# Quantised attention: running sums in PSUM, multiplied in place by ratios of scales, and rotated queries and keys

**Profiler page.** The page is one execution under the profiler, slowest core; times in us unless marked ns, Lnnn a source line. Parts: engine busy times, 40 slices in busy tenths (PEclk is TensorE's granted clock), DMA queues, the critical chain, the costliest instruction groups (busy, mean ns, idle before and its releaser), DMA issues. The chain is left out here.

```text
span 468.4 us, 11246 instructions; the slowest of 8 cores (461.9 to 468.4 us)
## 1 busy us (share of the span) xinstructions
PE 394.9 (84%) x3932; PEld 338.0 (72%) x3932; DVE 364.2 (78%) x949; ACT 297.8 (64%) x958; POOL 256.4 (55%) x228
## 2 busy tenths in 40 slices
PE   3788994889996769968799997998998899759996
PEld 2756774856776769967698887887887796757665
DVE  1664537576659758898999999999987899848796
ACT  1132532445761159967679889789889898619462
POOL 0000002610432158988799887787898899813633
PEclk9799797979999789995798999999999999979999
DMA  6999934129993479999999999999999999998001
GB/s 174 324 327 325 331 128 137 46 50 303 324 329 118 155 245 269 338 340 333 300 335 336 329 313 334 331 319 312 319 308 334 332 321 306 342 342 283 0 1 45
DMA packets 37723, 122.24 MB, mean 261 GB/s; under 512 B 7442, under 2 KB 7954, under 8 KB 37412
## 3 DMA queue, kind: packets, MB, share of 16 engines
q1 hardware_dynamic: 34434, 120.45, 78.9%
q10 hardware_dynamic: 3234, 1.09, 1.1%
HBM read 120.99 MB, written 0.52 MB: 259 GB/s over the span
## 5 line engine op out<-in xcount | busy, mean ns | idle before, releaser
L1684 PE MATMUL g_bank<-g_low_XH,ring 128*128 128x128 f16 x768 | 99.9, 230 | 16.5 <-DVE g_low_acc L1417 14.3
L1417 DVE SCALAR_TENSOR_TENSOR g_low_acc<-g_bank,g_low_ST,g_low_acc 128x128 f32<-128x128 f32 x380 | 101.8, 337 | 7.1 <-PE g_bank L1685 5.9
L1685 PE MATMUL g_bank<-g_low_XL,ring 128*128 128x128 f16 x768 | 99.9, 230 | 0.0
L1684 PEld LDWEIGHTS g_bank<-g_low_XH,ring 128*128 128x128 fp8e4 x768 | 79.0, 103 | 21.4 <-issue 17.2
L1685 PEld LDWEIGHTS g_bank<-g_low_XL,ring 128*128 128x128 fp8e4 x768 | 79.5, 103 | 1.4 <-issue 1.3
L1368 POOL TENSOR_TENSOR g_low_acc<-g_low_acc,g_z 128x512 f32<-128x512 f32 (+1 forms) x54 | 67.2, 1245 | 10.1 <-ACT g_z L1576 4.0
L253 POOL TENSOR_TENSOR WL<-ring,WH 128x512 fp32r<-128x512 f32 x25 | 34.3, 1387 | 67.8 <-ACT WH L244 65.7
L1417 DVE SCALAR_TENSOR_TENSOR g_acc_o<-g_bank,g_low_STO,g_acc_o 128x128 f32<-128x128 f32 x248 | 66.2, 340 | 1.7 <-PE g_bank L1685 1.6
L1684 PE MATMUL g_bank<-g_CH,ring 128*128 128x128 f16 x512 | 60.8, 219 | 4.2 <-ACT g_z L1576 2.1
L1576 ACT ACTIVATE g_z<-g_bank,g_low_ST 128x128 f32<-128x128 f32 x204 | 57.9, 443 | 8.1 <-PE g_bank L1685 8.0
L1685 PE MATMUL g_bank<-g_low_CL,ring 128*128 128x128 f16 x512 | 60.7, 219 | 0.0
(11 more groups left out here) (326 smaller groups left out, 816.4 us busy)
## 6 DMA issues: line engine op xcount, KB each, us to landing
ring<-in_g_stream SPq DMA_DIRECT2D x160, 512.0 KB, 10.8
ring<-in_m_stream SPq DMA_DIRECT2D x26, 512.0 KB, 19.7
ring<-in_f_stream SPq DMA_DIRECT2D x24, 512.0 KB, 19.2
ring<-in_a_stream SPq DMA_DIRECT2D x8, 512.0 KB, 16.1
residual<-in_x SPq DMA_DIRECT2D x4, 256.0 KB, 6.3
early<-in_a_read SPq DMA_DIRECT2D x1, 1024.0 KB, 14.0
early<-in_m_read SPq DMA_DIRECT2D x1, 1024.0 KB, 8.8
early<-in_g_scale_rows SPq DMA_DIRECT2D x1, 768.0 KB, 6.3
```

Source lines behind the costliest of these rows:

```text
L1417: dve.scalar_tensor_tensor(out=dst, in0=src, scalar=scale, in1=dst, op0=ALU.mult, op1=ALU.add)\
L1684: pe.matmul(y, codes[:, c], high, start=True, stop=False)
L1685: mm = pe.matmul(y, codes[:, c], low, start=False, stop=True)
```

**Old kernel.**

- median of the timed runs: 478.79 us
- profiled execution, its own time: 470.19 us
- its span on the slowest core: 468.4 us
- TensorE, VectorE, ScalarE, GpSimd busy: 84%, 78%, 64%, 55% of the span
- spans of the 8 cores: 461.9 to 468.4 us, granted clock 0.931 to 0.945
- first and last weight product of the quantised stage: start at 161.7 us and 403.9 us of the span
- DMA: 122.24 MB, mean 261 GB/s
- DMAs of the quantised weights: 160 of 512 KB, 10.8 us from issue to landing
- DMAs of the FFN's weights: 24 of 512 KB, 19.2 us from issue to landing

**Reference program.**

```python
NH, NKV, HD = (32, 8, 128); GS = 128; ZERO = 8.0
def _dequant_matmul(x, qw, scales):
    w = (qw.astype(jnp.float32) - ZERO) * jnp.repeat(scales, GS, axis=0)
    return x @ w
q = _dequant_matmul(hidden_states, qw_q, scales_q).reshape(b, s, NH, HD).transpose(0, 2, 1, 3)
k = _dequant_matmul(hidden_states, qw_k, scales_k).reshape(b, s, NKV, HD).transpose(0, 2, 1, 3)
v = _dequant_matmul(hidden_states, qw_v, scales_v).reshape(b, s, NKV, HD).transpose(0, 2, 1, 3)
q = _apply_rope(q, cos, sin); k = _apply_rope(k, cos, sin)   # x*cos + rotate_half(x)*sin
...
scores = jnp.einsum('bhqd,bhkd->bhqk', q, k) / math.sqrt(HD)
...
ctx = jnp.einsum('bhqk,bhkd->bhqd', attn, v)
ctx = ctx.transpose(0, 2, 1, 3).reshape(b, s, NH * HD)
return _dequant_matmul(ctx, qw_o, scales_o)
```

**Change tried.** A running sum now stays in one PSUM bank. After the products of tile k have been added to it, the whole bank is multiplied in place by scale(k) / scale(k+1), and the products of the next tile accumulate on top; the last tile's multiplication is by its own scale. One engine does a whole tile, VectorE in one instruction or ScalarE in four; a small model in the kernel shares the tiles out. There are 16 such chains (12 of q, k, v with 16 tiles, 4 of the output columns with 32), six banks hold open ones, and the order of tiles in the stream interleaves them. The ratios of q, k and v are computed in the MLP stage, those of the output in the attention stage. GpSimd no longer sums tiles. Queries and keys are rotated in full, with the halves swapped by partition, and the scores take one product a head. Lines of the same code in other places, and lists of semaphores and buffers, are left out:

```diff
+CHAINS = [(m, i) for m, i in SETS if m != "o"] + [("o", n) for n in range(COLS)]
+QKV_CHAINS = len(CHAINS) - COLS
+CHAIN_BANKS = 6
+SETTLE = {"v": 4, "k": 12, "q": 9}
+BEGIN, APART = 10, 18
+SCORES, MAX, EXP, INVERT, NORMALISE, TURN, COPY, VALUES, HIGH, LOW, SUM, SUM_ADD = 0, 0, 5, 7, 10, 14, 16, 20, 23, 26, 33, 35
+CONTEXT = LOW + 2
+SHARES = (6, 6, 4, 4, 2, 2)
...
+def length(chain):
+    return NH if chain[0] == "o" else KD
+
+
+def bank_of(n):
+    return n % CHAIN_BANKS if n < QKV_CHAINS else n - QKV_CHAINS
+
+
+def tile_order():
+
+
+    order, done, credit, used = [], [0] * len(CHAINS), [0] * len(CHAINS), [-99] * len(CHAINS)
...
+    def open_(n, t):
+        if done[n] == length(CHAINS[n]):
+            return False
+        m, _ = CHAINS[n]
+        if done[n] == 0:
+            before = [x for x in range(n) if bank_of(x) == bank_of(n)]
+            if any(x not in last or t < last[x] + SETTLE[CHAINS[x][0]] for x in before):
+                return False
+        if m == "o":
+            i = done[n] // REP
+            return i < len(begins) and t >= begins[i] + CONTEXT
...
+        ready = [n for n in range(len(CHAINS)) if open_(n, t)]
+        for at, n in enumerate(ready[:len(SHARES)]):
+            credit[n] += SHARES[at]
+        for gap in (4, 3, 2, 1):
+            found = [n for n in ready[:len(SHARES)] if t - used[n] >= gap]
+            if found:
+                break
+        n = max(found, key=lambda n: (credit[n], -n))
...
+class Ratios:
...
+    def vector(self, eng, n):
+        self.begin(eng, n)
+        top = self.least[:, 0, :, :]
+        if n == 1:
+            step = eng.tensor_reduce(top, self.size, AXX, ALU.max)
+        elif n == 2:
+            step = eng.tensor_scalar(top, top, 2.0 ** -70, 2.0 ** -100, ALU.mult, ALU.max)
+        elif n == 4:
+            step = eng.tensor_tensor(self.ratios, self.size, self.every(0), ALU.is_lt)
+        else:
+            step = eng.reciprocal(self.size, self.ratios)
+        step.then_inc(self.done, 1)
...
+        if n == 3:
+            step = eng.tensor_scalar(self.least[:, 1, :, :], self.least[:, 0, :, :], 2.0, None, ALU.mult)
+        elif n == 5:
+            step = eng.tensor_tensor(self.ratios, self.ratios, self.every(1), ALU.mult)
+        elif n == 6:
+            step = eng.tensor_tensor(self.ratios, self.ratios, self.scales, ALU.add)
+        else:
+            part = self.ratios[:, :, :, 0:self.count - 1]
+            step = eng.tensor_tensor(part, part, self.size[:, :, :, 1:], ALU.mult)
...
+    RATIO_AT = {14: 0, 16: 1, 17: 2, 18: 3, 20: 4, 22: 5, 24: 6, 26: 7, 28: 8}
...
+        by_vector, count, scaled_count = [], {True: 0, False: 0}, []
+        for slot in range(G_TILES):
+            for vector, amount in asked.get(slot, ()):
+                work[vector] = max(work[vector], PACE * slot) + amount
+            ends = {vector: max(work[vector], PACE * slot) + (68 if vector else 113) for vector in (True, False)}
+            vector = ends[True] <= ends[False]
+            work[vector] = ends[vector]
+            by_vector.append(vector)
+            count[vector] += 1
+            scaled_count.append(count[vector])
...
+        def wait_settled(eng, chain):
+
+            m, i = chain
+            if m == "v":
+                wait_scaled(eng, chain, KD - 1)
             else:
...
+                eng.wait_ge(rope_mult, zero_order[chain] + 1)
+
+
+        def target(n, k):
+
+            m, i = CHAINS[n]
+            if k == length(CHAINS[n]) - 1 and m in "vo":
+                return (VF if m == "v" else OF)[i]
+            return None
...
-            def pair(n, k, p):
...
-                pool.tensor_tensor(dst, dst, src, ALU.add).then_inc(z_added, 1)
...
-            def merge(n):
...
-                pool.tensor_tensor(a[:, 2:4, :], a[:, 2:4, :], a[:, 4:6, :], ALU.add).then_inc(merged, 1)
...
+            def tile(t, n, k):
+                pass
 
             def add_turned(i):
-                pool.wait_ge(rope_mult, i + 1)
+                pool.wait_ge(rope_mult, zero_order["k", i] + 1)
                 dst = KT[:, 4 * i:4 * i + 4, :]
                 pool.tensor_tensor(dst, dst, turn[:, :, :], ALU.add).then_inc(k_rotated, 1)
 
-            items = [(after(n, MERGE), lambda n=n: merge(n)) for n in QKV]
-            items += [(after(K_SET[i], K_ADD), lambda i=i: add_turned(i)) for i in K_SET]
-            run(pool, pair, hooked(*items))
+            def rotate_q(i):
+                pool.wait_ge(rope_mult, zero_order["q", i] + 1)
+                dst = QC[i % len(QC)][:, :, :]
+                pool.tensor_tensor(dst, dst, QS[i % len(QS)][:, :, :], ALU.add).then_inc(q_rotated, 1)
+
+            items = [(after(("k", i), K_ADD), lambda i=i: add_turned(i)) for i in range(2)]
+            items += [(after(("q", i), K_ADD + 1), lambda i=i: rotate_q(i)) for i in range(NKV)]
...
-            def pair(n, k0, p):
...
-                        dve.scalar_tensor_tensor(out=dst, in0=src, scalar=scale, in1=dst, op0=ALU.mult, op1=ALU.add)\
...
+            def tile(t, n, k):
+                if not by_vector[t]:
+                    return
+                dve.wait_ge(st.codes_used, t + 1)
+                if n >= QKV_CHAINS and k == 0:
+                    dve.wait_ge(ratios.done, Ratios.STEPS)
+                if n < QKV_CHAINS:
+                    scales = MS[:, n, k, :]
+                else:
+                    scales = MO[:, n - QKV_CHAINS, :, k]
+                dst = target(n, k)
+                dve.tensor_tensor(blocks4(bank(n)[:, :]) if dst is None else dst[:, :, :], blocks4(bank(n)[:, :]),
+                                  scales.unsqueeze(2).broadcast_to([P, 4, P]), ALU.mult).then_inc(scaled[True], 1)
...
+            def rotate(chain):
+                m, i = chain
+                a = blocks4(bank(N_OF[chain])[:, :])
+                dve.wait_ge(zero_done, zero_order[chain] + 1)
                 if m == "q":
                     if i >= len(QC):
                         dve.wait_ge(scores_done, i - len(QC) + 1)
-                    dve.tensor_tensor(QC[i % len(QC)][:, :, :], a[:, 0:4, :], bc(rt[:, 0, :]), ALU.mult)
-                    dve.tensor_tensor(QS[i % len(QS)][:, :, :], a[:, 0:4, :], bc(rt[:, 1, :]), ALU.mult).then_inc(rope_mult, 1)
+                    dve.tensor_tensor(QC[i % len(QC)][:, :, :], a, bc(rt[:, 0, :]), ALU.mult)
+                    dve.tensor_tensor(QS[i % len(QS)][0:HALF, :, :], a[HALF:P], bc(rt[HALF:P, 1, :]), ALU.mult)
+                    dve.tensor_tensor(QS[i % len(QS)][HALF:P, :, :], a[0:HALF], bc(rt[0:HALF, 1, :]), ALU.mult)\
+                       .then_inc(rope_mult, 1)
...
-            def pair(n, k0, p):
...
-                        last = act.activation(dst, bank[:, (2 * e + j) * P:(2 * e + j + 1) * P], ACT.Copy, scale=scale)
...
+            def load_router():
+
+                act.wait_ge(zero_done, len(ended))
+                act.dma_start(env["early"][:, :, 0:AR], t["f_router"]).then_inc(env["router_loaded"], 16)
+
+            def tile(t, n, k):
+                if by_vector[t]:
+                    return
+                act.wait_ge(st.codes_used, t + 1)
+                if n >= QKV_CHAINS and k == 0:
+                    act.wait_ge(ratios.done, Ratios.STEPS)
+                dst = target(n, k)
+                for j in range(4):
+                    src = bank(n)[:, j * P:(j + 1) * P]
+                    scale = MS[:, n, k, j:j + 1] if n < QKV_CHAINS else MO[:, n - QKV_CHAINS, j, k:k + 1]
+                    last = act.activation(src if dst is None else dst[:, j, :], src, ACT.Copy, scale=scale)
+                last.then_inc(scaled[False], 1)
...
+            def tile(t, n, k):
+                chain = CHAINS[n]
+                if t % GROUP == 0:
+                    st.wait_loaded(pe, "g", t)
+                if k:
+                    wait_scaled(pe, chain, k - 1)
+                else:
+                    for before in [x for x in range(n) if bank_of(x) == bank_of(n)][-1:]:
+                        wait_settled(pe, CHAINS[before])
+                if chain[0] == "o":
+                    if k % REP == 0:
+                        pe.wait_ge(ctx_low, k // REP + 1)
+                    high, low = CH[k // REP][:, k % REP, :], CL[k // REP][:, k % REP, :]
+                else:
+                    if n == 0 and k % 4 == 0:
+                        pe.wait_ge(x_low, k // 4 + 1)
+                    elif n < 4 and k == 0:
+                        pe.wait_ge(x_low, 4)
+                    high, low = XH[:, k, :], XL[:, k, :]
+                codes = st.codes(t)
+                for j in range(4):
+                    c = slice(j * P, (j + 1) * P)
+                    pe.matmul(bank(n)[:, c], codes[:, c], high, start=k == 0 and j == 0, stop=False, skip_group_check=True)
+                    mm = pe.matmul(bank(n)[:, c], codes[:, c], low, start=False, stop=j == 3, skip_group_check=True)
+                mm.then_inc(st.codes_used, 1)
...
```

(104 more changed lines are left out.)

305 lines of the change are left out of this document (109 added, 196 removed).

**Predicted.** The weight stream was to bound the attention stage, ending it at about 391 instead of 403.9 us: 12 us gained, with 3 us for an earlier start against 3 us of stalls, so 478.8 falls to 467 us, range 459 to 481.

**Effect.** Slower: a run takes 2.0% more time than it did.

The changed kernel takes 480.67 us (median of 11 runs), the kernel before 473.94 us (10 runs); the ratio is 1.0201, with a 95% interval of 1.017 to 1.0232. It is slower, where 467 us was forecast. In some executions of either kernel the cores of one die show a lower granted clock and the time is longer; the medians hold these executions and the ratio leaves them out, so it is not the quotient of the medians. The profiled execution took 480.01 us, and its span on the slowest core is 478.2 us, 9.8 us more than before. VectorE is busy for 69% of the span (78% before), ScalarE for 53% (64%), GpSimd for 16% (55%), and TensorE for 82% (84%).

A forecast was written before the change was run, and what follows sets the result against it.

The forecast's parts named there:

- What was summed: Attention stage, 161.7 to 403.9 us: per-tile engine work, TensorE's products and the weight stream, for a gain of 12 us.
- the stream becomes the limit of the stage: Attention stage: weight loads at 1.61 us a group bound it, so the last products end at about 391 us, not 403.9.
- VectorE and ScalarE at 180 us of work leave room: Attention stage: 320 tiles' scaling shared out, with some 40 us of softmax and rotation per engine, takes about 180 us, below 242.
- the way to a slower kernel: Attention stage: a quarter of the tiles find too few open chains, TensorE's clock falls, about 495 us; slower had chance 0.15.
- the FFN behind just moves forward: FFN after the attention stage: its some 60 us start earlier at unchanged length, as its own groups land by 430 us.
- the forecast's 12 us: Whole kernel: gain from the attention stage's earlier end, span 468.4 to about 456 us, time 478.8 to about 467 us.

**Why the prediction was wrong.**

The main cause of the slower kernel is work that the change puts into the stage ahead: nine dependent steps, shared by ScalarE, VectorE and GpSimd, that work out the ratios during the MLP stage. With these steps left out the changed kernel takes 463.9 us and is faster than before (ratio 0.991); with them added to the kernel before, that one is slower by 2.9% (1.012 to 1.047, from two executions) and its attention stage begins some 10 us later, as late as the changed kernel's. TensorE's two long waits in the MLP stage, 5.7 and 5.1 us, come and go with the steps: 5.7 and 5.2 us in the kernel before with them, 0.2 and 1.5 us in the changed kernel without.

- *What was summed.* This is the step that failed first. The forecast counted only the attention stage. The ratio steps were in the diff and are not in the sum at all: they were put at nothing, without a reason. They are 8.2 us on VectorE (1.5, 0.2, 1.6 and 5.0 us) and 9.3 us of long operations on GpSimd (2.8, 3.6 and 2.9 us), in an MLP stage where VectorE splits the weights that TensorE needs next. The stage ends 10.4 us later: VectorE waits 3.0 us in its queue for a GpSimd step, the reciprocal takes 5.0 us, and three 0.69 us splits take 6.4 us beside GpSimd. With GpSimd's steps cut short, in a round at a lower clock, the kernel was level with before (0.997, 0.9934 to 1.0007), though its attention stage still began some 5 us late. The Trainium skill ("SBUF — State Buffer", Who interferes with whom) has VectorE operations with two SBUF inputs and GpSimd operations that read SBUF exclude each other for a whole instruction; the trace agrees: the splits have two such inputs, and the first of the three began 0.4 us after a GpSimd step of 2.9 us, took 3.07 us and ended 0.55 us after that step.
- *That the stream becomes the limit of the stage, with the last product at 391 us.* This step failed too: the last product came at 412.6 us. The DMA share was 1.0 from 180 us on in both kernels, but that was the ring being refilled ahead, not TensorE being held back: with half of the weights' bytes left out from the 25th group on the weight products took as long, 243.5 us in the old form and 243.8 us in the new. A busy stream was read as a binding one, though no wait of TensorE in the stage named it.
- *That VectorE and ScalarE at 180 us of work leave room.* Right as a sum and wrong as a limit. The stage's weight products took 240.5 us, against 242.2. Counting from each weight product to TensorE's next instruction, their time rose from 189 to 194 us, and TensorE's other work fell from 53 to 46 us with 32 score products fewer, among others. What the change took from the engines' load came back, as I read it, as latency: each tile's products wait for the scaling of the tile before them in the same bank, 15.8 of 32 us of TensorE's named waits. With three quarters of that scaling left out on top of half of the weights' bytes, the weight products took 221.9 us instead of 243.8, at the same number of products (one run each, on two chips); that cut took load off VectorE and ScalarE too, so the length of the handoff and the queue on these engines are not told apart. The handoffs had been named as the way to a slower kernel, for a quarter of the tiles and 495 us; they cost the hoped-for gain rather than time on top.
- *That the FFN behind just moves forward.* This is where the stream does bind. The attention stage's end did become shorter, by 4.9 us from the last weight product to VectorE's last operation (10.9 to 6.0 us). But the stage's barrier waits for SyncE, which issues the FFN's 24 groups in some 1.5 us each. The ring's refills follow the weight products, which began 10.4 us late; the DMA share was 0.25 from 160 to 170 us (0.86 before), 0.63 to 180 us and 0.99 or more from there to 430 us, so the stream could not catch up: VectorE stood idle for 8.5 us at the barrier instead of 3.0. With half of the weights' bytes left out that idle time was 1.0 us. In the kernel before SyncE was done at 416.6 us, so even without the late start the FFN stage of that core could not have begun at 406 us, as the forecast's 12 us would have it, unless the refills too came sooner.
- *The size.* Forecast were 12 us less; measured are 9.8 us more in the spans: 10.4 for the late start and 5.5 for the barrier, less 6.6 for the stage itself, and 0.5 behind it. The 467 us were counted from a median of 478.8 us over two runs; ten runs gave 473.9 us, and from there the same 12 us would have led to 462 us. That the measured 480.7 us lies inside the forecast's range of 459 to 481 us is luck of that base.

Not settled: how the 0.9% by which the changed kernel without its ratio steps beats the kernel before divides. The new wait of GpSimd in the MLP stage, for VectorE's low parts of the input, gave 0.2% alone (0.9983, 0.9949 to 1.0017), inside its interval. In the profiled runs, cores 0 to 3, the changed kernel without the steps begins the attention stage some 3 us earlier than the kernel before (155.9 to 157.5 us against 159.3 to 161.7) and takes 6.0 us instead of 10.9 from the last weight product to VectorE's last operation; why it begins earlier stays open. The ratio steps of the output projection, in the attention stage (3.4 us of them VectorE's reciprocal), were not varied by themselves, nor was the number of open sums. And no run had the whole change with the ratios worked out elsewhere.

**What to carry to other kernels.**

Price what a change adds to other stages as carefully as what it does in its own; a few dependent steps on an engine that feeds another in order cost their waits and the time of all that queues behind them. A DMA share of 1.0, as here, need not mean that a product waits for data: look for a wait that names it, and look at barriers, where an engine that only issues loads, held up by the stream, counts like any other (7.3 us here). A running sum that two engines touch in turn can swap load for latency; whether more open sums would hide it was not tested here.

**What the runs showed of the hardware.**

- With 1280 of 2560 weight products left out, the mean granted clock of TensorE from 180 to 410 us was 0.75, against 0.94 in a run on another chip with all of them (both with half of the weights' bytes left out), so more of the time was spent at its level of 1.2 GHz and less at 2.4 GHz, and the products still took 231.9 us. This test took work off TensorE and clock from it at once.
- Loads that fill the first 64 of 128 partitions moved 201 GB/s at a DMA share of 1.03 (200 to 220 us of the changed kernel with these loads), full ones 335 GB/s at 0.99. The Trainium skill ("SBUF — State Buffer", Door 1: The DMA port swizzle) has partitions 0 to 63 reach 8 of the 16 DMA ports, with 196 GB/s measured for them and 328 GB/s for all 128; the trace agrees. From the 201 GB/s, half of a group's bytes (262 KB) took about 1.3 us, not half of 1.6.
- VectorE's reciprocal took 4.96 us for 128x768 elements, 6.5 ns an element of a partition; a comparison of the same shape took 1.56 us.
- SyncE's issue of one 512 KB load of the FFN's weights took 1.49 us (median of 24) in both kernels, where the DMA share was 1.0, and 0.33 us where half of the bytes ahead of them were left out.
